# Graph network on one core: scale roots ahead of state sums in the second and fifth walk phase, turned message sums in the fourth

### What is the reference?

```python
h = relu(layernorm(x));  x = x + L0(h)   # two graph convolutions, scaled by 1/sqrt(degree)
h = relu(layernorm(x));  x = x + L1(h)   # concat([h, segment_sum(h[src], dst) / deg]) @ W.T + b
h = relu(layernorm(x));  x = x + L2(h)   # SAGE:
#   agg = segment_sum(h[src], dst) / max(deg, 1)
#   g   = relu(h @ W_self1 + agg @ W_neigh1 + b1)        (128 -> 256)
#   out = g @ W_self2 + segment_sum(g[src], dst) / deg @ W_neigh2 + b2
h = relu(layernorm(x));  x = x + L3(h)   # edge MLP with gelu, segment_sum, node MLP, layernorm
```

### What was edited?

In the second and fifth phase VectorE's `roots` and `offsets` stand at the end of the slot's layer norm, ahead of `added`, and ScalarE's `deviations` stand ahead of `turned` and `product`; in the fifth, `turned` now also stands ahead of `product`. In the fourth phase ScalarE copies the eight message tiles of a window from the ring into a fixed buffer `MS` (the memory of `HO`), and these are the stationary side of the sums, with `OH` moving, so the sums come out with the features on the partitions. The four transposes and the copy of their result are gone; VectorE multiplies the turned sums by a row of inverse degrees, which a DMA spreads over the partitions into `ES`, and writes `HT` itself. The inverse-degree rows are made and stored in the preparation. The lags of the fourth phase's parts shift with this.

```diff
 # SyncE, preparation
+            sp.wait_ge(s_rgc, 1)
+            sp.dma_start(rdr_row.rearrange("(k c) p -> c k p", k=Q4), q(rgT[:, :])).then_inc(s_rst, 16)
 # SyncE, fourth phase
-            staggered(sp, [(0, loaded(4, h3_d, Z, ...)), (0, loaded(4, states[3], XB, ...)),
-                           (2, whole_rows(4, states[4], T2, ...)), (2, placed(4, tabs[0], T1, ...))])
+            def scales4(i, b):
+                g = 2 * i + b
+                need(sp, s_ht, g + (at(4, "ht") - 1))
+                stand(sp)
+                sp.dma_start(ES[:, b, :], rdr_row.rearrange("(g j) p -> g (j p)", j=Q4)[ds(g, 1), :].broadcast_to([P, W4])).then_inc(rl[b], 16)
+            staggered(sp, [(0, scales4), (0, loaded(4, h3_d, Z, ...)), (3, loaded(4, states[3], XB, ...)),
+                           (5, placed(4, tabs[0], T1, ...)), (5, whole_rows(4, states[4], T2, ...))])
 # ScalarE, second phase
-            staggered(act, [(4, normed(2, None)), (1, sums(1)), (4, turned(2)), (5, product(2)), (3, deviations(2, ...))])
+            staggered(act, [(4, normed(2, None)), (1, sums(1)), (3, deviations(2, ...)), (4, turned(2)), (5, product(2))])
 # ScalarE, fourth phase
+            def step_tiles(i, b):
...
+                act.wait_ge(tiles_ready, ((v[15] >> 16) & 511) + (TILES * 3 + 1))
+                stand(act)
+                act.wait_ge(win_done, w + WINS * 3)
+                stand(act)
+                for k in range(US):
+                    last = copy(MS[:, k, :], M[:, :, :].rearrange("p t d -> p (t d)")[:, ds(rows_at[k], P)])
+                last.then_inc(s_ms, 1)
-            staggered(act, [(5, product(4)), (0, sums(3)), (2, turned(4)), (3, hidden4)])
+            staggered(act, [(6, product(4)), (0, step_tiles), (1, sums(3)), (4, hidden4)])
 # ScalarE, fifth phase
-            staggered(act, [(4, normed(5, None)), (1, sums(4)), (5, product(5)), (4, turned(5)), (3, deviations(5, ...)), (4, turned_stored(5, h5_d))])
+            staggered(act, [(4, normed(5, None)), (1, sums(4)), (3, deviations(5, ...)), (4, turned(5)), (5, product(5)), (4, turned_stored(5, h5_d))])
 # TensorE, fourth phase
+                        if ph == 3:
+                            last = mm(banks[:, ds(sums_at[k], P)], MS[:, k, :], OH[:, b * US + k, :],
+                                      start=False, stop=False, skip_group_check=True)
+                            continue
                         last = mm(banks[:, ds(sums_at[k], P)], OH[:, b * US + k, :], source[:, ds(rows_at[k], P)],
                                   start=False, stop=False, skip_group_check=True)
-            staggered(pe, [(0, walk(3)), (2, turn_rows(4, HO)), (3, hidden4), (4, out4)])
+            staggered(pe, [(0, walk(3)), (3, hidden4), (4, out4)])
 # VectorE, preparation
+            link(v.tensor_scalar(rgT[:, :], ps[3][0:BC, :], 1.0, None, ALU.max))
+            v.reciprocal(rgT[:, :], rgT[:, :]).then_inc(s_rgc, 1)
 # VectorE, second phase (the fifth alike)
-            staggered(dve, [(5, roots), (5, offsets), (4, summed_rows), (4, stats), (4, variances), (0, onehots(1)),
+            staggered(dve, [(4, summed_rows), (4, stats), (4, variances), (0, onehots(1)), (4, roots), (4, offsets),
                             (6, added(2, ...))], chain, 2)
 # VectorE, fourth phase
-                v.tensor_tensor(q(HO[:, b, :]), q(held(i, b)), by_row, ALU.mult).then_inc(s_pre, 1)
+                v.tensor_tensor(HT[:, b, :], held(i, b), ES[:, b, :], ALU.mult).then_inc(s_ht, 1)
-            staggered(dve, [(0, onehots(3)), (5, added(4, ...)), (1, pre4), (3, based4)], chain, 1)
+            staggered(dve, [(0, onehots(3)), (6, added(4, ...)), (2, pre4), (5, based4)], chain, 1)
```

More of the change, by code:

```diff
@@ L147, in program @@
         deg_row = dram("deg_row", [BLOCKS, P])
+        rdr_row = dram("inverse_degree_row", [BLOCKS, P])
         steps_d = dram("message_steps", [1, WINS, STEPW], I32)
@@ L188, in program @@
         XZ = sb("XZ", [P, 4, W4]); XB = XZ[:, 0:2, :]; Z = XZ[:, 2:4, :]; HO = sb("HO", [P, 2, W4]); HT = sb("HT", [P, 2, W4])
+        MS = HO[:, :, :].rearrange("p b (j d) -> p (b j) d", j=Q4)
         T12 = sb("T12", [P, 2, 2, W4]); T1 = T12[:, :, 0, :]; T2 = T12[:, :, 1, :]; src2T = sb("src2T", [P, TILES], I32)
@@ L211, in program @@
         dT = tmp("dT", [BC, 2, W4]); blkrep = tmp("blkrep", [BC, Q4, P]); nblk = tmp("nblk", [BC, Q4, P])
-        dgT = tmp("dgT", [BC, W4])
+        dgT = tmp("dgT", [BC, W4]); rgT = tmp("rgT", [BC, W4])
         ge = tmp("ge", [BC, 512])
@@ L265, in program @@
         link_v = sem("vector_link")
-        s_x1 = sem("x_biased")
+        s_x1 = sem("x_biased"); s_rgc = sem("inverse_rows_read"); s_rst = sem("inverse_rows_stored"); s_ms = sem("tiles_in_steps")
+        rl = pair("inverse_rows_loaded")
         s_var = sem("variances_made"); s_sd = sem("deviations_made"); s_pre = sem("rows_prepared"); s_ho = sem("rows_normed"); s_tr = sem("rows_turned"); s_ht = sem("turned_copied")
@@ L274, in program @@
         est = pair("messages_stored"); etl = pair("messages_loaded")
-        ONE = {"pre": [1] * 7, "var": [1, 0, 1, 1, 0, 1, 1], "sd": [1, 0, 1, 1, 0, 1, 1], "ho": [1, 1, 1, 1, 0, 1, 0], "tr": [1] * 7, "ht": [1] * 7,
+        ONE = {"pre": [1, 1, 1, 1, 0, 1, 1], "var": [1, 0, 1, 1, 0, 1, 1], "sd": [1, 0, 1, 1, 0, 1, 1], "ho": [1, 1, 1, 1, 0, 1, 0], "tr": [1, 1, 1, 1, 0, 1, 1], "ht": [1] * 7,
                "mm": [1, 1, 1, 0, 1, 1, 1], "t1": [1, 1, 1, 0, 1, 1, 0], "t2": [0, 0, 1, 0, 1, 1, 0],
@@ L483, in _ @@
             kept(3, "sh", sh)
-            staggered(sp, [(0, loaded(4, h3_d, Z, (s_mma, "mma"), in_)), (0, loaded(4, states[3], XB, (s_t2, "t2"), late)),
-                           (2, whole_rows(4, states[4], T2, (s_t2, "t2"), sv)), (2, placed(4, tabs[0], T1, (s_t1, "t1"), st))])
+            sp.wait_ge(s_rst, 16)
+            def scales4(i, b):
[3 more added lines that the diff above has]
+                sp.dma_start(ES[:, b, :], rdr_row.rearrange("(g j) p -> g (j p)", j=Q4)[ds(g, 1), :].broadcast_to([P, W4])).then_inc(rl[b], 16)
+            staggered(sp, [(0, scales4), (0, loaded(4, h3_d, Z, (s_mma, "mma"), in_)), (3, loaded(4, states[3], XB, (s_t2, "t2"), late)),
+                           (5, placed(4, tabs[0], T1, (s_t1, "t1"), st)), (5, whole_rows(4, states[4], T2, (s_t2, "t2"), sv))])
             kept(4, "sv", sv)
@@ L699, in do @@
                     act.wait_ge(s_tr, g + (at(d, "tr") + 1))
-                    if d in (4, 6):
+                    if d == 6:
                         need(act, s_mma, g + (at(d, "mma") - 1))
@@ L738, in do @@
                     act.wait_ge(win_done, w + (WINS * ph + 1))
-                    used = "var" if ph + 1 in (2, 3, 5) else "pre"
-                    need(act, s_var if used == "var" else s_pre, w + (at(ph + 1, used) - 2))
+                    used = {2: "var", 3: "var", 4: "ht", 5: "var"}.get(ph + 1, "pre")
+                    need(act, {"var": s_var, "ht": s_ht, "pre": s_pre}[used], w + (at(ph + 1, used) - 2))
                     need(act, ev_act, w + WINS * ph)
@@ L768, in _ @@
             settled(act, 1)
-            staggered(act, [(4, normed(2, None)), (1, sums(1)), (4, turned(2)), (5, product(2)), (3, deviations(2, (s_pre, at(2, "pre"))))])
+            staggered(act, [(4, normed(2, None)), (1, sums(1)), (3, deviations(2, (s_pre, at(2, "pre")))), (4, turned(2)), (5, product(2))])
             settled(act, 2)
@@ L779, in hidden4 @@
                 nc.scalar.activation(H[:, b, 1, :], ps[6], ACT.Relu, bias=b1col[:, 1:2]).then_inc(s_hid, 1)
+            def step_tiles(i, b):
+                w = 2 * i + b
+                v = nc.values_load_multi_w_load_instructions(
+                    tab_p[0:1, ds(w, 1), :].rearrange("o w k -> o (w k)"), engines=[act.engine], min_val=0, max_val=1 << 28,
+                    skip_runtime_bounds_check_because=why)[1]
+                rows_at = [nc.s_assert_within(x, 0, (RING - 1) * P, skip_runtime_bounds_check_because=why) for x in v[0:8]]
+                act.wait_ge(tiles_ready, ((v[15] >> 16) & 511) + (TILES * 3 + 1))
[5 more added lines that the diff above has]
+                last.then_inc(s_ms, 1)
             settled(act, 3)
-            staggered(act, [(5, product(4)), (0, sums(3)), (2, turned(4)), (3, hidden4)])
+            staggered(act, [(6, product(4)), (0, step_tiles), (1, sums(3)), (4, hidden4)])
             settled(act, 4)
-            staggered(act, [(4, normed(5, None)), (1, sums(4)), (5, product(5)), (4, turned(5)), (3, deviations(5, (s_pre, at(5, "pre")))), (4, turned_stored(5, h5_d))])
+            staggered(act, [(4, normed(5, None)), (1, sums(4)), (3, deviations(5, (s_pre, at(5, "pre")))), (4, turned(5)), (5, product(5)), (4, turned_stored(5, h5_d))])
             def messages(i, b):
@@ L896, in do @@
                     need(pe, s_ht, g + at(d, "ht"))
-                    if d == 4:
-                        need(pe, s_t1, g + (at(4, "t1") - 2))
-                        need(pe, s_t2, g + (at(4, "t2") - 2))
```

(19 more changed lines are left out.)

### What did one profiled run look like?

One profiled execution on the slowest core, in us unless ns is written; L12 is line 12 of the kernel. 1 busy time (PEld: TensorE's weight loads), 2 busy tenths in 40 slices (PEclk: granted clock), 3 DMA queues, 4 the chain that ended last, 5 costly groups with the idle time before them and its releaser, 6 DMA issues. The chain is left out here.

```text
span 5292.5 us, 129823 instructions
## 1 busy us (share of the span) xinstructions
PE 4126.0 (78%) x23476; PEld 3100.1 (59%) x23477; DVE 3384.3 (64%) x12175; ACT 2880.2 (54%) x6080; POOL 3081.5 (58%) x3244
## 2 busy tenths in 40 slices
PE   6977776776688886776499999988887267777777
PEld 2334444776577765665477777767776145555555
DVE  7988894664377775786333333328886257777777
ACT  6835552775366664775333333327775245655565
POOL 0057773777655675767643345536567577777771
PEclk9989997998799998787699999999998679999999
DMA  0023332776455554887444444438887356666664
GB/s 22 0 63 105 101 105 77 217 218 192 121 174 165 176 181 148 267 267 236 141 138 132 135 138 146 151 119 271 279 283 255 122 160 201 203 196 202 198 199 145
DMA packets 584982, 879.45 MB, mean 166 GB/s; under 512 B 96714, under 2 KB 252114, under 8 KB 584890
## 3 DMA queue, kind: packets, MB, share of 16 engines
q1 hardware_dynamic: 456314, 646.24, 36.8%
q0 software_dynamic: 100352, 180.83, 14.2%
q10 hardware_dynamic: 28224, 51.39, 2.6%
HBM read 465.62 MB, written 412.49 MB: 166 GB/s over the span
## 5 line engine op out<-in xcount | busy, mean ns | idle before, releaser
L985 PE MATMUL banks<-M,OH 128*128 x9408 | 1427.7, 309 | 418.1 <-POOLq L603 212.8
L985 PEld LDWEIGHTS banks<-M,OH 128*128 128x128 f32 x9408 | 1291.4, 211 | 478.0 <-issue 452.8
L574 POOL DMA_INDIRECT M<-table_a,six x1176 | 1123.0, 955 | 470.7 <-issue 327.1
L574 POOL DMA_INDIRECT M<-table_b,six x784 | 776.3, 990 | 680.9 <-PE banks L985 449.1
L663 ACT ACTIVATE AG<-banks x1176 | 634.4, 590 | 764.4 <-PE banks L985 732.5
L681 ACT ACTIVATE HO<-H,BI,SC 128x128 f32 (+1 forms) x1176 | 484.2, 482 | 283.6 <-DVE BI L1399 259.1
L569 POOL DMA_INDIRECT edges_by_block<-pack,pos_i x392 | 377.8, 964 | 420.3 <-DVE pos_i L1238 308.3
L1352 DVE TENSOR_TENSOR OH<-banks,dstrel 128x1024 f32<-128x1024 f32 x392 | 478.7, 1222 | 125.4 <-PE banks L985 113.2
L574 POOL DMA_INDIRECT M<-table_pairs,dix x392 | 403.1, 1028 | 119.5 <-issue 100.6
L663 ACT ACTIVATE HT<-banks 128x512 f32<-128x512 f32 x686 | 406.9, 593 | 93.5 <-PE banks L901 86.9
L574 POOL DMA_INDIRECT M<-table_pairs,six x392 | 377.5, 963 | 128.2 <-issue 111.0
(11 more groups left out here) (293 smaller groups left out, 7838.5 us busy)
## 6 DMA issues: line engine op xcount, KB each, us to landing
XZ<-state SPq DMA_DIRECT2D x490, 256.0 KB
table_a<-T SPq DMA_DIRECT2D x294, 256.0 KB
state<-T SPq DMA_DIRECT2D x294, 256.0 KB
state<-H SPq DMA_DIRECT2D x196, 256.0 KB
h_turned<-HT ACTq DMA_DIRECT2D x196, 256.0 KB
table_pairs<-T SPq DMA_DIRECT2D x98, 512.0 KB
M<-messages SPq DMA_DIRECT2D x98, 512.0 KB
XZ<-in_x SPq DMA_DIRECT2D x194, 256.0 KB
```

Source lines behind the costliest of these rows:

```text
L574: nc.gpsimd.indirect_dma_start(out=M[:, slot, :], out_offset=None, in_=table, in_offset=bass.IndirectOffsetOnAxis(ap=idx, axis=0)).then_in ...
L985: last = mm(banks[:, ds(sums_at[k], P)], OH[:, b * US + k, :], source[:, ds(rows_at[k], P)], start=False, stop=False, skip_group_check=True)
```

### How fast was the old version?

| what | before |
|---|---|
| time, median of 3 runs | 5299.61 us (5296.61 to 5311.13) |
| time of the profiled execution | 5294.31 us |
| its span in the profile | 5292.5 us |
| mean granted TensorE clock | 0.91 of full speed |
| TensorE matmul busy | 4126.0 us (78%) |
| VectorE busy | 3384.3 us (64%) |
| ScalarE busy | 2880.2 us (54%) |
| GpSimd busy | 3081.5 us (58%) |

### What did the forecast say?

The prediction took TensorE to bound the fourth phase, and GpSimd's gathers to bind the second after 65 or so groups. It summed 5299.6 - 43 - 29 + 3 + 2 = 5233 us, range 5200 to 5267.

### Did it help?

New time over old: 0.9873, so faster.

The changed kernel takes 5236.22 us (median of 4 runs, 5224.73 to 5238.91) beside 5299.0 us for the kernel before: ratio 0.9873 over all runs of both, with the 95% interval 0.9852 to 0.9894. It is 1.3% faster by the ratio; the medians lie 63 us (1.2%) apart. Its profiled execution took 5224.73 us with a span of 5222.9 us, so the two profiled spans differ by 69.6 us, somewhat more than the medians.

What follows compares the result with a forecast made beforehand.

Steps and rivals of the forecast that it cites:

- Fourth phase, forecast -43 us: Fourth phase, bound by TensorE: the transposes' 0.44 us of each 9.33 us group go, 98 groups give 43 us.
- The copies on ScalarE, forecast 3.3 us a window and hidden: Fourth phase: eight 128x128 copies a window take about 3.3 us and fit beside the products' some 7 us, no wait showing.
- the feared way to slower: Fourth phase: ScalarE's eight copies don't fit, TensorE waits about 1 us a window (98 us), ending near 5330 us; slower 0.06.
- Second phase, forecast -29 us: Second phase: `normed` starts about a microsecond earlier, most of TensorE's 0.90 us idle before a window goes, 29 us saved.
- The chain: Second phase: TensorE idles 0.90 us behind the sums copy, behind `normed` (waited 1.28 us), the offsets, `added` (waited 1.47 us).
- the term of 0.45 us a group: Second phase: idle time saved per group with TensorE 85% busy, 0.45 us for 65 or so groups, 29 us.
- The number of groups, about 65: Second phase: groups that gain 0.45 us each before GpSimd's gathers bind, 65 or so.
- the limit that the forecast named: Second phase: GpSimd's gathers bind after 65 or so groups, which ends the gain of 0.45 us a group.
- Fifth phase, forecast +3 us: Fifth phase: earlier `normed` cancels against `product` behind `turned`, later `added` and later state load; a few microseconds lost, plus 3.
- Preparation, forecast +2 us: Preparation: two added small VectorE operations and a store cost plus 2 us.

### Why was the prediction right in the total, and where its terms were off?

The forecast was 5233 us (5200 to 5267), faster; measured were 5236.22 us, ratio 0.9873. The cause: the fourth phase, bound by TensorE, lost its four transposes (46.5 us), the second phase lost a chain of waits (41.7 us), and the fifth phase, with nearly the same reordering, became 20.2 us longer. Term by term, with the stretches from the first to the last of each phase's own instructions ("old" and "new" orders are those of the kernel before and of the changed kernel):

**Fourth phase, forecast -43 us, measured -46.5.** The main cause of the gain: a phase in which TensorE was busy all the time lost its four transposes, 0.44 us of a 9.33 us period. The period became 8.89 us, and 98 x 0.44 = 43 us is nearly all. With this part alone the kernel took 5245.4 us, ratio 0.9911, and the phase 856.4 us instead of 902.9. Leaving out three of the four transposes, without turning anything, shortened the period by 0.21 us and the phase by 21.4 us; and with the sides exchanged the sums took 2.00 us and the products 6.89 us a window, as before. So the removed transposes are the gain, not the exchange of the sides. The price of a row of small operations isn't its length divided by their number: three of four were worth 0.21 us, and the one that was left held the other 0.23. Why it holds so much is not shown.

**The copies on ScalarE, forecast 3.3 us a window and hidden; measured 1.71 us and hidden.** The conclusion held, the size was off by half. The estimate took the duration from copies of the same 128x128 shape that carry a scale and a bias for each partition: 0.48 us each, 1.65 for four. The plain tile copies took 0.29 us each and 1.71 for eight. By the Trainium skill, page "ScalarE: Activation LUTs", section "What ACT_TABLE_LOAD costs", an operation of N elements with immediate scale and bias takes 186 + 0.833 N ns, each pointer operand adds about 93 ns, and neighbours overlap by about 93 ns. An estimate by that page for N = 128 is 293 ns without and 479 ns with two pointer operands (a scale and a bias read for each partition). The trace agrees: the medians were 294 and 479 ns. The slack was tested too: copying every tile twice left the fourth phase at 856.3 us. So the feared way to slower, a wait of about 1 us a window, was far off.

**Second phase, forecast -29 us, measured -41.7.** The chain was named rightly: the offsets stood behind `added`, `added` behind `product`, and `normed`, the copy of the sums and TensorE's next window behind the offsets. ScalarE's wait for the offsets fell from 75.3 to 2.3 us in 400 us, and TensorE's busy share from 87% to 93% (346.53 and 371.21 us of 400, the latter with this part alone). Mis-sized was the term of 0.45 us a group. From 1500 to 1800 us the kernel before worked off 50 groups and the changed one 57, so a group took 6.00 us and then 5.26: 0.74 us less. TensorE's idle time, which the forecast counted, fell from 0.81 us a group (300 - 259.41 over 50) to 0.32 (300 - 281.94 over 57): 0.49 us, close to the 0.45. The rest was not in the forecast: TensorE's own busy time fell from 5.19 to 4.95 us a group, with the granted clock at 0.97 before and 1.00 after. By the clocks, 3% of 5.19 us, or 0.16 of these 0.24 us, is an estimate for the clock's part; the remainder is open. The number of groups, about 65, was right: the changed kernel had begun 66 by 1800 us (the kernel before 58). 66 x 0.74 = 49 us, of which some 7 us were given back behind that point: GpSimd made 81 gathers in 100 us there, the limit that the forecast named, and the remaining 32 groups took 211.7 us, where the kernel before had 253.5 us for its 40. What the forecast did not see is that both engines must be changed together: with ScalarE's new order alone the kernel was unchanged (ratio 0.9999), with VectorE's alone the phase became 20 us shorter, with both 43 us shorter.

**Fifth phase, forecast +3 us, measured +20.2.** This is the failed step. The forecast named two effects, the earlier `normed` and the later `product` with a later load of the state behind it, and took them to cancel. They don't: with the old orders put back in this phase alone the kernel took 5198.89 us, ratio 0.9828 against 0.9873 with the new ones, and the phase 560.5 us instead of 581.6. The later load was not the price. Issued ahead of the stores, it left the phase at 573.7 us with the new orders and at 553.0 us with the old ones, some 8 us less each time, which is hardly more than the spread of this stretch between executions (558.5 to 564.8 us with the old orders). So the loss of about 20 us is the same without it. `product` behind `turned` isn't it alone either: put back in front, it left the phase at 582.9 us.

What the runs do show is a pattern. VectorE is the busiest in this phase beside TensorE (81% of 3600 to 3900 us in the kernel before). With the old orders nothing in its slot waits long for ScalarE in 3600 to 3900 us: 2.9 us for `product` in the kernel before, 5.8 us in the changed kernel with the old orders put back, none for the square root. Every other order that was tried makes it wait (all numbers but the phase are of these 300 us):

| fifth phase's orders, ScalarE / VectorE | phase | VectorE's waits in 300 us (us) | clock |
|---|---|---|---|
| old / old (kernel before) | 561.4 | product 2.9, load 23.2 | 0.99 |
| old / old (put back in the changed kernel) | 560.5 | product 5.8, load 11.3 | 0.98 |
| new / new (changed kernel) | 581.6 | product 20.0, load 13.6, `normed` 12.9 | 0.97 |
| new with product first / new | 582.9 | product 7.0, load 27.3, `normed` 12.9, square root 2.0 | 0.95 |
| old / new | 587.0 | square root 31.1, load 2.9, `normed` 7.3 | 0.95 |
| new / old | 591.8 | product 23.5 | 0.99 |
| new / new, load ahead | 573.7 | product 36.3 | 0.97 |
| old / old, load ahead | 553.0 | product 1.8 | 0.99 |

In the second phase it was the reverse: `product` already stood behind `turned` there and VectorE waited 48.0 us for it in 400, and the new order brought that to 29.6. So much the same reordering took waits from VectorE where they stood and put them where there were none. That this is the cause is argued from the table, not shown: a longer period lengthens the waits as well, and in the variant with `product` first the waits that replaced it are the load and, by the profile, `normed`. What the runs show is that the orders cost the 20 us, and that neither the load nor the place of `product` alone does. Which wait sets the longer period stays open.

Could TensorE's clock be it? In 3600 to 3900 us the granted clock was 0.97 with the new orders and 0.99 before, and in the variant with `product` first a stretch of 5 us fell to 0.50, which is the lower of the two levels (1.2 GHz), right after one in which TensorE was busy for 2.52 us of 5. Windows of that variant (TensorE, its weight loads, VectorE, ScalarE, GpSimd, clock, DMA share, GB/s):

```profile
3840.00:3845.00 5.00, 2.52 (x13) 1.79 (x12) 3.23 (x12) 4.14 (x11) 3.78 (x4) 0.89 0.91 263
3845.00:3850.00 5.00, 5.00 (x21) 4.58 (x21) 3.62 (x13) 1.77 (x5) 3.83 (x4) 0.50 0.89 304
```

The whole phase settles it, first with the old orders put back, then in the changed kernel:

```profile
3489.10:4049.60 560.50, 455.66 (x2833) 398.17 (x2833) 422.54 (x1521) 374.68 (x860) 354.56 (x383) 0.96 0.79 269
```

```profile
3492.20:4073.80 581.60, 458.08 (x2829) 398.99 (x2827) 422.95 (x1518) 382.03 (x858) 352.79 (x382) 0.95 0.77 258
```

TensorE was busy 2.4 us longer for the same work, while the phase took 21.1 us longer; the other 18.7 us are time in which TensorE stood idle. So a slower clock is at most a small part of the changed kernel's loss. In the variants with mixed orders and with `product` first it weighs more: TensorE was busy 463 to 465 us there, 8 to 9 us above the old orders.

**Preparation, forecast +2 us, measured 0**: the second phase began at 1454.8 us, before at 1454.9.

In sum, -42 - 46 + 20 stands against -29 - 43 + 3 + 2. That the total came out within 4 us is luck: the second phase gave 13 us more and the fifth took 17 us more than forecast, two errors of opposite sign, and the smaller ones of the fourth phase (3 us more) and of the preparation (2 us less) cancel the rest.

### What carries over to other kernels?

Where one engine is busy all the time, the period between two like instructions gives the worth of a removed one directly; where several engines pass work around a loop, a reorder must be judged by each engine's waits in that very loop, since nearly the same reordering gained 42 us in one phase and lost 20 in its twin. A reorder over two engines is to be timed whole and in each half: one half here was worth nothing, the other half of the gain, and both together all of it. And time the phases apart: the sum hid a 20 us loss whose removal alone gives 0.4%.

### What did the runs show of the hardware that was not expected?

- Plain copies of 128x128 on ScalarE took 1.71 us for eight, those with a scale and a bias for each partition 1.65 us for four.
- A single transpose between other products held 0.23 us of TensorE's period (mean of 75 windows, 0.11 to 0.38), each of three more beside it 0.07 us.
- With TensorE idle 0.32 us a group instead of 0.81, its granted clock was 1.00 instead of 0.97 over 300 us of the second phase, and its own work took 4.95 us a group instead of 5.19; so the gain was larger than the idle time that went.
- SyncE's order mattered less than the wait for it suggested. With the old orders the waits for the load were 11.3 to 23.2 us in 300 us; with the load issued ahead they were gone and the whole phase was only some 8 us shorter. In that run VectorE's idle time before the same operation, with no releaser in the profile, was 29.8 us where the run without it had 21.8.
